# A new opening for a fused adapter-and-attention kernel: logits first, identity folded into the weight, tables from PSUM

**Trace summary.** How to read it: one execution, slowest core, us unless ns; L and a number is a source line. 1 busy time by engine, 2 the same in 40 slices (tenths; PEclk the granted TensorE clock), 3 DMA queues, 4 the chain that set the end, 5 groups by cost and what they waited for, 6 DMA issues and landing times.

```text
span 1181.1 us, 28974 instructions
## 1 busy us (share of the span) xinstructions
PE 1126.0 (95%) x6656; PEld 1000.5 (85%) x6656; DVE 906.4 (77%) x1908; ACT 727.6 (62%) x1669; POOL 715.6 (61%) x885
## 2 busy tenths in 40 slices
PE   5927999999999999999999999999999999999996
PEld 4716888888988888888988888888988889888885
DVE  6726787777877787777877787777877787777875
ACT  4313666676666666676666666676666666666662
POOL 2624666766667666766667666766666666665550
PEclk8967999999999999999999999999999999999999
DMA  6444544344434444344434434344444444334410
GB/s 238 108 120 160 131 120 121 96 126 118 116 104 115 115 118 122 95 127 118 116 101 117 115 117 119 99 128 118 116 98 121 115 116 119 86 108 113 111 53 27
DMA packets 208444, 135.35 MB, mean 115 GB/s; under 512 B 162585, under 2 KB 166938, under 8 KB 208418
## 3 DMA queue, kind: packets, MB, share of 16 engines
q1 hardware_dynamic: 202866, 117.46, 36.8%
q0 software_dynamic: 5120, 16.78, 5.0%
q10 hardware_dynamic: 432, 0.80, 0.2%
HBM read 126.55 MB, written 8.40 MB: 114 GB/s over the span
## 4 chain that ended last, share of the span: by engine, by line
PE 91%; DVE 3%; DMA 2%; SPq 1%; issue 1%; POOL 1%; ACT 0%; DVEq 0%; POOLq 0%; ACTq 0%
PE bT L548 12%; PE bO L416 9%; PE bO L417 9%; PE bO L418 9%; PE bQ L416 7%; PE bQ L418 7%; PE bQ L417 7%; PE two_banks L417 6%; PE two_banks L418 6%; PE two_banks L416 6%; PE bK L418 3%; PE bK L416 3%; PE bK L417 3%; PE bW L528 2%; SPq L329 1%
## 5 line engine op out<-in xcount | busy, mean ns | idle before, releaser
L645 ACT ACTIVATE pt<-bT 128x512 fp32r<-128x512 f32 x320 | 189.8, 594 | 203.5 <-PE bT L548 203.4
L1068 DVE CUSTOM_DVE_ANT_0 pr<-two_banks,mask,small 128x640 f32<-128x640 f32 x256 | 225.3, 880 | 56.0 <-PE two_banks L418 53.7
L892 DVE TENSOR_TENSOR pt<-bT,pt 128x512 fp32r<-128x512 f32 x320 | 219.5, 687 | 45.5 <-ACT pt L645 40.1
L775 ACT ACTIVATE pr<-pr,small 128x640 f32<-128x640 f32 x256 | 211.2, 825 | 3.8 <-DVE small L1068 3.8
L1310 POOL TENSOR_SCALAR small<-small 128x1 f32<-128x1 f32 x64 | 14.8, 231 | 260.1 <-ACT kwork L768 260.0
L548 PE MATMUL bT<-ident,pr 128*128 128x128 f32 x1280 | 171.6, 273 | 0.7 <-ACT pr L775 0.7
L416 PE MATMUL two_banks<-kT,qT 128*128 128x320 f32 x512 | 163.7, 320 | 2.5 <-DVE pt L892 1.4
L417 PE MATMUL two_banks<-kT,qT 128*128 128x320 f32 x512 | 158.7, 310 | 0.0
L418 PE MATMUL two_banks<-kT,qT 128*128 128x320 f32 x512 | 158.4, 309 | 0.0
L548 PEld LDWEIGHTS bT<-ident,pr 128*128 128x128 f32 x1280 | 147.6, 141 | 9.8 <-DVE pt L892 0.9
L416 PE MATMUL bO<-pt,vs 128*128 128x512 f32 x320 | 126.1, 394 | 2.9 <-DVE acc L1090 2.9
(11 more groups left out here) (190 smaller groups left out, 2898.4 us busy)
## 6 DMA issues: line engine op xcount, KB each, us to landing
xs<-xT_scratch SPq DMA_DIRECT2D x62, 512.0 KB, 4.5
kraw<-in_kc SPq DMA_DIRECT2D x1024, 16.0 KB
mask<-mask_scratch SPq DMA_DIRECT2D x64, 256.0 KB, 3.9
rope<-rope_scratch SPq DMA_DIRECT2D x64, 256.0 KB, 4.1
wraw<-in_wq SPq DMA_DIRECT2D x30, 256.0 KB, 2.6
wraw<-in_wo SPq DMA_DIRECT2D x30, 256.0 KB, 2.6
wraw<-in_wkv SPq DMA_DIRECT2D x28, 128.0 KB, 2.4
xT_scratch<-pt SPq DMA_DIRECT2D x6, 512.0 KB, 4.3
```

What stands on the lines that cost most here:

```text
L645: return nc.scalar.activation(dst, src, ACT.Copy)
L775: nc.scalar.activation(pr[:, h, :], pr[:, h, :], ACT.Exp, bias=mins[:, h:h + 1], scale=-1.0, accum_out=sums[:, m, h:h + 1]).then_inc(exp_d ...
L892: return nc.vector.tensor_tensor(dst, src, hi.bitcast(FP32), ALU.subtract)
L1068: nc.vector.tensor_tensor_reduce(out=pr[:, h, :].rearrange("p (a n) -> p a n", a=2), in0=bS, in1=mask[:, m, :].rearrange("p (a n) -> p a n ...
```

**Timings so far.**

| what | value |
|---|---|
| median of 3 runs | 1183.03 us (1181.86 to 1183.97) |
| the profiled execution's own time | 1183.0 us |
| its span | 1181.1 us |
| granted TensorE clock, mean | 0.981 |
| TensorE busy | 1126.0 us (95%) |
| VectorE, ScalarE, GpSimd busy | 906.4, 727.6, 715.6 us |

**Computes.**

```python
# x: (8, 128, 512) f32.  Stage 0: linear layer with gated low-rank adapters
base = x @ W.T                                   # W (512, 512)
logits = x @ Wr.T + 5.0 * one_hot(language)      # 8 experts
topw, topi = top_k(logits, 2)
gates = sum(one_hot(topi) * softmax(topw))       # (8, 128, 8)
h = einsum('btd,erd->bter', x, A)                # 8 experts x rank 16
x = x + base + 2.0 * einsum('bter,bte,eor->bto', h, gates, B)
# Stage 1: attention with a paged cache, 32 query heads on 8 key heads, D = 128
q, k, v = x @ Wq.T, x @ Wk.T, x @ Wv.T           # q (8,128,32,128), k, v (8,128,8,128)
q = rope(rmsnorm(q, q_norm_w), pos); k = rope(rmsnorm(k, k_norm_w), pos)
kc, vc = k_cache[block_table], v_cache[block_table]   # 16 pages of 32 keys = 512 keys
scores = q @ concat(kc, k).T / sqrt(128)         # cached keys behind cache_seqlens masked
x = x + (softmax(scores) @ concat(vc, v)) @ Wo.T
```

**Change tried.** The rows of x arrive transposed in `acc`, and the eight rows' adapter and router products run first, as plain float32 matmuls of the unsplit operands. GpSimd adds an identity to the transposed W0, so that `x @ (W0 + I)` holds the sum with x. The base product of a row stays open in its own PSUM bank until the adapter's product is added to it there; ScalarE copies the finished bank to `acc`. The router runs once for all eight rows. The small inputs come in two arrays (`whole`, `real`) laid out by the host. Sine and cosine are written to PSUM; VectorE forms the tables of every row from there, directly at their place for the first two rows, and eight stores of whole rows follow for the later reads. The first head's weights are split by ScalarE and GpSimd after the logits. The work of x1 for rows 4 to 7 is moved into a `first_group` written out ahead of the loops, whose bodies stay as they were.

```diff
+            def add_identity(c):                       # GpSimd
+                pool.wait_ge(ident_ready, 1)
+                pool.wait_ge(w0_in[c], 16)
+                block_c = w0raw[c][:, c * P:(c + 1) * P]
+                nc.gpsimd.tensor_tensor(block_c, block_c, ident[:, :], ALU.add).then_inc(w0_eye, 1)
...
-            def x_products(b):                         # TensorE
-                for c in range(KT):
-                    mm3(bT[j][:, :], [xs[:, j, a, c, :] for a in range(2)],
-                        [w0T[:, a, c, :] for a in range(2)], c == 0, c == KT - 1)
-                for c in range(KT):
-                    last = mm3([bQ, bO][j][:, 0:HL], [xs[:, j, a, c, :] for a in range(2)],
-                               [raT[:, a, c, :] for a in range(2)], c == 0, c == KT - 1)
+            def h_products(b):
+                pe.wait_ge(xraw_in[b], 16)
+                wait(pe, a_hl, b - 1)
+                for c in range(KT):
+                    last = nc.tensor.matmul([bQ, bK][b % 2][:, 0:HL], acc[:, b, c * P:(c + 1) * P],
+                                            raraw[:, c * HL:(c + 1) * HL], start=c == 0, stop=c == KT - 1)
+            def base(b):
+                pe.wait_ge(a_lo, b + 1)
+                if b >= 6:
+                    pe.wait_ge(*((rope_ready, ROWS) if b == 6 else (c_xlo, 4)))
+                xb = x_parts(b)
+                for c in range(KT):
+                    mm3(row_bank[b], [xb[:, a, c * P:(c + 1) * P] for a in range(2)],
+                        [w0T[:, a, c, :] for a in range(2)], c == 0, False)
             def lora(b):
-                mm3(bT[b % 2][:, :], ..., True, True).then_inc(c_lora, 1)
+                mm3(row_bank[b], ..., False, True).then_inc(c_lora, 1)
...
+            for b in range(ROWS):
+                h_products(b)
+            for b in range(4):
+                base(b)
+            gated_T(0)
+            gated_T(1)
+            base(4)
+            for b in range(4):
+                lora(b)
+            base(5)
+            for b in range(4):
+                x1_T(b)
             kv_proj(-1, 0, False)
             q_proj(-1, 1, False)
+            base(6)
+            base(7)
             k_new_T(-1, 1)
+            lora(7)
+            lora(6)
+            kv_proj(-1, 1, False)
             q_T(-1, 1)
-            pe.wait_ge(c_xlo, ROWS)
-            turn(0, True, True)
+            first_group()
+            turn(0, True, True, 1)
...
+            def rope_tables(b):                        # VectorE
+                if b == 0:
+                    dve.wait_ge(wn_ready, 1)
+                    dve.wait_ge(c_T, 2)
+                    dve.wait_ge(sin_ready, 1)
+                    dve.wait_ge(cos_ready, 1)
+                to = rope_stage(b).rearrange("p (s w k n) -> p w s k n", s=2, w=2, k=2)
+                for w in range(2):
+                    wave = (cost, sint)[w][:, b * half_hd:(b + 1) * half_hd]
+                    last = nc.vector.tensor_tensor(to[:, w], wave.unsqueeze(1).unsqueeze(1).to_broadcast(
+                        [P, 2, 2, half_hd]), by[:, w], ALU.mult)
+                last.then_inc(rope_ready, 1)
-            def x_add(b):
-                nc.vector.tensor_tensor(acc[:, b, :], bT[b % 2][:, :], acc[:, b, :], ALU.add).then_inc(a_add, 1)
...
+            add_identity(0)                            # GpSimd, in this order
+            lengths()
+            add_identity(1)
+            add_identity(2)
+            add_identity(3)
+            page_rows()
+            table_weights()
             gather_values(0, 0, 0)
             gather_values(1, 1, 0)
+            pool.wait_ge(h_done, ROWS)
+            nc.gpsimd.memset(mask[:, 0, CACHE:KEYS], 0.0).then_inc(tail_clear, 1)
+            for i in range(NF):
+                first_rest(i)
             k_cache_lo(-1, 1)
```

More of the change, by code:

```diff
@@ L144, in build @@
         bKn = bK[:, 2 * HD:3 * HD]
+        cost, sint = bQ[:, :], bK[:, :]
         scores_done, q_done, kv_done = (sem(n) for n in ("scores_done", "q_done", "kv_done"))
@@ L191, in hold @@
             eng.sem_inc(held, 1)
-        prep = [(lb, [lbT[:, a, :] for a in range(2)])]
+        wrawflat = flat(wraw[:, :, :])
+        stage = [wrawflat[:, i * QW:(i + 1) * QW] for i in range(3)]
+        first = []
+        for i in range(2):
+            first.append((wkv[2 * i:2 * i + 2].rearrange("c p n -> p c n"), stage[i].rearrange("p (c n) -> p c n", c=2),
+                          [wkvT[:, 0, a, 2 * i:2 * i + 2, :] for a in range(2)]))
         for c in range(KT):
-            prep.append((wq[c], [wqT[:, 0, a, c, :] for a in range(2)]))
@@ L197, in build @@
-        for c in range(0, KT, 2):
-            prep.append((wkv[c:c + 2].rearrange("c p n -> p c n"),
-                         [wkvT[:, 0, a, c:c + 2, :].rearrange("p c n -> p (c n)") for a in range(2)]))
+            first.append((wq[c], w0raw[c], [wqT[:, 0, a, c, :] for a in range(2)]))
+        NKV, NF = 2, len(first)
+        first_wo = []
         for h in range(REP):
-            prep.append((wo[h], [woT[:, 0, a, h, :] for a in range(2)]))
-        NPREP = len(prep)
-        stage = [wraw[:, 0, 0:QW], wraw[:, 1, 0:QW], mask[:, 0, 0:QW], qwork[:, 4, :]]
@@ L204, in build @@
-        NS = len(stage)
-        beside_row = [range(2 * b, min(2 * b + 2, NPREP)) for b in range(ROWS)]
-        gated_bank = [halves[0], bO[:, :]]
+            place = mask[:, 1, 0:DM] if h == 3 else stage[(2, 0, 1)[h]]
+            first_wo.append((wo[h], place, [woT[:, 0, a, h, :] for a in range(2)]))
+        lbraw = prflat[:, KT * DM:(KT + 1) * DM]
+        gated_bank = [bQ[:, :], bK[:, :]]
+        row_bank = [bW[:, :], bO[:, :], halves[0], halves[1], bT[0][:, :], bT[1][:, :], bQ[:, :], halves[1]]
@@ new lines, in load_w0 @@
+            def load_w0(c):
+                sp.dma_start(w0raw[c], w0[c]).then_inc(w0_in[c], 16)
+            load_x_row(0)
+            sp.dma_start(ints[:, :], whole).then_inc(whole_in, 16)
+            sp.dma_start(reals[:, :], real).then_inc(real_in, 16)
+            load_w0(0)
+            load_w0(1)
+            load_x_row(2)
+            load_w0(2)
+            load_w0(3)
+            for b in range(4, ROWS):
+                load_x_row(b)
+            sp.dma_start(lbraw, lb).then_inc(lb_in, 16)
@@ L304, in _, with load_first_wo @@
+            for i in range(NF):
+                wait(sp, w0_lo, i - NKV + 1)
+                sp.dma_start(first[i][1], first[i][0]).then_inc(first_in[i], 16)
+            def load_first_wo(h):
+                if h == 3:
+                    sp.wait_ge(c_hg, 2)
+                elif h:
+                    sp.wait_ge(first_lo, h)
+                sp.dma_start(first_wo[h][1], first_wo[h][0]).then_inc(first_wo_in[h], 16)
+            load_first_wo(0)
             sp.wait_ge(mrow_ready, 1)
             sp.dma_start(mask_d, mrow).then_inc(mrow_out, 16)
-            half_hd = HD // 2
@@ L307, in _, with store_rope, store_x1 @@
[L307 to L310, removed]
+            def store_rope(b):
+                sp.wait_ge(rope_ready, b + 1)
+                sp.dma_start(rope_d[b], rope_stage(b)).then_inc(rope_out[b], 16)
+            def store_x1(b):
+                sp.wait_ge(c_xlo, b + 1)
+                sp.dma_start(xT_d[b].rearrange("p (a n) -> p a n", a=2), x1_place(b).bitcast(FP32)).then_inc(c_out[b], 16)
@@ L353, in turn @@
                     load_keys((t + 1) // PAIRS, b, j)
-                    if j == 0 and wqkv_on:
+                    first = isinstance(t, int) and t == 0
+                    if first and j == 0:
+                        sp.wait_ge(first_wo_lo, REP)
+                        load_wqkv(0)
+                        load_mask(1, 1)
+                        for b2 in range(4, ROWS):
+                            store_x1(b2)
+                    if j == (1 if first else 0) and wqkv_on:
                         wait(sp, wq_lo, t + 1)
@@ L447, in lora @@
                 pe.wait_ge(c_lo, i + 1)
-                if b < 2:
-                    pe.wait_ge(a_add, ROWS - 1 + b)
-                else:
-                    pe.wait_ge(c_x1, b - 1)
                 if b == 0:
-                    pe.wait_ge(prep_lo, 1)
-                mm3(bT[b % 2][:, :], [hgT[i][:, a, k * P:(k + 1) * P] for a in range(2)],
-                    [lbT[:, a, :] for a in range(2)], True, True).then_inc(c_lora, 1)
+                    pe.wait_ge(lb_lo, 1)
+                mm3(row_bank[b], [hgT[i][:, a, k * P:(k + 1) * P] for a in range(2)],
+                    [lbT[:, a, :] for a in range(2)], False, True).then_inc(c_lora, 1)
             def x1_T(b):
-                pe.wait_ge(c_x1, b + 1)
-                wait(pe, c_xlo, b - 1)
+                pe.wait_ge(c_x1, lora_order.index(b) + 1)
+                if b == 6:
+                    pe.wait_ge(q_copied, 1)
+                if b == 7:
+                    pe.wait_ge(c_xlo, 7)
                 for c in range(KT):
```

(216 more changed lines are left out.)

566 lines of the change are left out of this document (221 added, 345 removed).

**Predicted.** The prediction took the opening to be bound partly by TensorE, partly by one chain of small transfers. Its terms, 12 + 13 + 8 - 3 = 30 us, put first scores near 72 us and the total at 1153 us, range 1139 to 1168.

**After the run.** The edit saved 3.0% of the run time.

The changed kernel takes 1146.95 us (median of 4 runs, 1146.57 to 1148.38) against 1183.34 us before: ratio 0.9696, 95% interval 0.9680 to 0.9713, so 36.4 us less. The span of the profiled execution goes from 1181.1 to 1144.4 us.

What follows compares the result with a forecast made beforehand.

Steps and rivals of the forecast that it cites:

- the place (the opening alone): Opening before the first scores at 102.89 us: the change acts only there; some 1,078 us behind run the same loops.
- The small products save 12 us.: Adapter and router products in the opening: 96 split ones, 26 us in all, become 32 unsplit ones; 12 us saved.
- the guess of 9 to 18 us for the new ones: Adapter and router products in the opening: 32 unsplit ones cost more apiece, perhaps twice, so 9 to 18 us.
- The 21 us of idle TensorE between 60 and 100 us go, since the tables no longer pass through DRAM.: Opening: VectorE tables from PSUM into SBUF remove 13 us idle between 60 and 80 us, about 8 between 80 and 100.
- The router in one piece, the low clock and the moved x1 work give back 3 us.: Opening and first attention group: serial router, table products ahead of base products, low clock, x1 work of four rows; 3 us lost.
- The strongest way to slower: Router chain and first group's x1 work stall TensorE over 30 us, low clock doubles the rest: about 1190 us; slower 0.02.

**Why the prediction held, and where its account was off.**

The forecast was 1153 us with a range of 1139 to 1168; the time is 1146.95 us. The direction and the place (the opening alone) were right; the gain was put at 30 us and was 36.4. One term of its sum was over six times too large, and terms that it had too small or not at all made up for it, so that the number came out near is in part luck.

**Main cause.** The first attention scores start at 63.4 us instead of 102.9 us, 39.5 us earlier, and everything behind them takes 2.8 us more. Of the 39.5 us, 14.1 are less busy time of TensorE and 25.5 less idle time. The largest single cause that a run isolates is the order of one DMA queue: the old kernel issued the first group's key pages behind eight table stores, and the reload of the tables behind 32 key pages, so that keys were split at 71.8 us and the tables were in at 86.8 us. TensorE waited 15.5 us for the first two rotated keys, and 9.4 us for the second half of the gates, since the router's exponential stands behind the keys in ScalarE's program. The old kernel with only the first group's pages and the reload moved forward takes 1164.4 us: 18.8 of the 36.4 us, and these two kinds of wait are 18.2 us shorter in it. A second run shows that the order of TensorE's work counts too: with four rows' base products put ahead of the last logits in the new kernel, it takes 1154.5 us, 7.5 us more. That is not the old kernel's order, so the 7.5 us are no share of the 36.4; how the gain beyond the 18.8 us divides was not taken apart.

**"The small products save 12 us."** The mechanism was misread. The forecast added up 96 records of 0.28 us to 26 us, but those records overlap: the next product starts 0.11 us after the one before, and the 96 kept TensorE busy for 11.65 us. The 32 unsplit ones kept it busy for 9.84 us. So they saved 1.8 us, and the guess of 9 to 18 us for the new ones, though it held, was taken from a sum that was twice too large. The other 12.3 us of TensorE's shorter busy time have sources that the forecast did not count as a gain: 22 matmuls of the x1 work now run behind the first scores, and the rest ran at a higher clock (mean granted clock up to the first scores 0.95, against 0.83 before). How the 12.3 us divide between these two was not measured by a run.

**"The 21 us of idle TensorE between 60 and 100 us go, since the tables no longer pass through DRAM."** The idle time went, 25.5 us of it, but this step named the wrong reason. With the tables of the first two rows sent through DRAM and read back in the new kernel, it took 1147.15 us, no more than without. The trip was cheap; its place behind the key pages in the queue was dear. The forecast mentioned the key pages but gave them no price of their own.

**"The router in one piece, the low clock and the moved x1 work give back 3 us."** Behind the first scores the new kernel takes 2.8 us more, where the x1 work of the last four rows now lies. But the forecast missed the price inside the opening: a VectorE sum of 64 columns in the router took 7.98 us in place of 0.23, beside GpSimd's splits of the first head's weights (six of about 1.25 us), and TensorE waited 6.6 us for the gates. With the splits held until VectorE was through with the angles the kernel took 1138.6 us, 8.3 us less. So the splits' early start costs time: they end at 31.8 us, and when they ended near 39.8 us instead nothing was late. The low clock was no loss at all but part of the gain.

**Why the gain was larger than forecast.** In the forecast's terms the profiled executions give 1.8 us for the small products in place of 12, 12.3 us for the rest of TensorE's busy time in place of nothing, 25.5 us of idle time in place of 21, and 2.8 us given back in place of 3: 36.8 us in place of 30 (1181.1 less 1144.4 us is 36.7).

**The strongest way to slower** had been a router chain and x1 work that stall TensorE for over 30 us. The chain was on the path, as the run with the late logits shows, but its stall was 6.6 us, and the low clock did not grow.

**How VectorE and GpSimd get into each other's way.** Three placings of the same splits tell it. Begun beside the router: the 64-column sum takes 7.98 us. Begun after the gates: the sum takes 0.23 us, and the angle operations 6.0 us more in all (0.69 becomes 1.78, 0.43 becomes 1.40), 1141.5 us. Begun after the angles: all are short, 1138.6 us. Subtractions with one operand in PSUM kept 0.69 us among the splits. The Trainium skill, page "SBUF — State Buffer", section "Who interferes with whom", says that a VectorE instruction with two SBUF inputs contends with a GpSimd instruction that reads SBUF, and so does one in a two-port mode, over a shared port pair that is an exclusive lock: whoever issues first has it for the whole instruction, and the other is blocked; a VectorE instruction with at most one SBUF input outside those modes does not contend. By that rule, the traces of the later placings agree: each delayed instruction waits about one split. The 7.98 us differ from it, as one instruction was kept out through six of GpSimd's. They differ in the order too: by the records the sum was the first, at 23.89 us, 0.5 us ahead of the first split (24.41). With a wait put between one split and the next, the sum took 1.91 us and the first scores came at 60.1 us; the kernel took 1143.8 us, a gain that its spread (1142.5 to 1147.7 us) leaves unsure.

What stays open: six splits without a break kept VectorE out to the end when they began beside the router (seen in the changed kernel and again, at 7.99 us, in the one with the DRAM trip), but let it in between one and the next when they began after the gates, or when the logits were late. The waits shorten the sum, but what decides between the two courses was not found.

**What to carry to other kernels.**

Before taking a transfer out of a slow stretch, look at what the queue issued ahead of it: here moving the reload and one set of pages ahead in the queue was worth 18.8 us. Before adding up matmul records to a cost, look at when each starts: records of 0.28 us that follow one another every 0.11 us cost 0.11 us each. Work that is off the path need not start as soon as its data are there when it slows the engine on the path; start it after the critical chain, and check that nobody waits for it. Order the opening so that the longest serial chain (here logits, router, gates) gets its inputs first, with the bulk matmuls filling the wait.

**What the runs showed of the hardware.**

- A VectorE addition of 128x64 float32 with both operands in SBUF, 0.23 us alone, took 7.98 us beside six GpSimd subtractions in a row (7.99 us in a second kernel), and 1.91 us when each subtraction waited for the one before it.
- A VectorE `tensor_scalar` of 128x512 float32 in SBUF took 0.43 us alone and 1.39 to 1.40 us between GpSimd subtractions; a subtraction with one operand in PSUM kept 0.69 us.
- 32 plain float32 matmuls of 136 columns stand as 64 records and kept TensorE busy for 9.84 us, 0.31 us each; the 96 split ones that they replace have records of 0.28 us but start every 0.11 us, and kept it busy for 11.65 us.
- Two 256 KB tables stored to DRAM from 45.56 us on were read back by transfers issued at 47.98 us and first used at 52.66 us; it cost nothing measurable (1147.15 against 1146.95 us).
